# 64-expert stage of a decoder kernel: up-weights of all experts held in SBUF, a block's weights copied by VectorE, weights of later layers loaded later

**Profiler page.** How to read it: one execution, slowest core, us unless ns; L and a number is a source line. 1 busy time by engine, 2 the same in 40 slices (tenths; PEclk the granted TensorE clock), 3 DMA queues, 4 the chain that set the end, 5 groups by cost and what they waited for, 6 DMA issues and landing times. The chain is left out here.

```text
span 2891.4 us, 59552 instructions
## 1 busy us (share of the span) xinstructions
PE 2320.5 (80%) x16940; PEld 1530.6 (53%) x16940; DVE 2080.1 (72%) x6348; ACT 1579.9 (55%) x6701; POOL 1065.2 (37%) x1274
## 2 busy tenths in 40 slices
PE   5999798998998975267705888999868888799845
PEld 3666455556775654257703444666435554466633
DVE  6777799897886767612435766888778888566677
ACT  4777566663333432023305997777447777555557
POOL 4544455430000000773666665554245554000022
PEclk9999899999999976589957999999889999899977
DMA  6400000000000002188920000000000000000000
GB/s 207 157 1 1 23 23 23 22 1 1 1 1 1 1 30 89 52 251 270 287 60 13 1 1 23 16 15 8 1 1 2 2 1 1 22 16 15 8 7 23
DMA packets 94216, 121.14 MB, mean 42 GB/s; under 512 B 15696, under 2 KB 52112, under 8 KB 93712
## 3 DMA queue, kind: packets, MB, share of 16 engines
q1 hardware_dynamic: 76560, 84.87, 9.2%
q0 software_dynamic: 8192, 16.79, 2.0%
q10 hardware_dynamic: 9216, 16.78, 1.6%
HBM read 74.35 MB, written 44.04 MB: 41 GB/s over the span
## 5 line engine op out<-in xcount | busy, mean ns | idle before, releaser
L746 ACT ACTIVATE L0x_probs<-bank,L0x_nmax 128x128 f32<-128x128 f32 x512 | 181.2, 370 | 115.7 <-DVE L0x_nmax L787 115.6
L746 ACT ACTIVATE L3a_probs<-L3a_scored,L3a_nmax 128x128 f32<-128x128 f32 x512 | 198.9, 390 | 77.1 <-POOL L3a_nmax L571 75.7
L746 ACT ACTIVATE L0a_probs<-bank,L0a_nmax 128x128 f32<-128x128 f32 x512 | 181.1, 371 | 75.7 <-DVE L0a_nmax L793 72.2
L746 ACT ACTIVATE L2x_probs<-bank,L2x_nmax 128x128 f32<-128x128 f32 x512 | 181.1, 371 | 69.7 <-DVE L2x_nmax L793 69.0
L2152 ACT ACTIVATE L2a_probs<-bank,L2a_nmax 128x128 f32<-128x128 f32 x512 | 180.0, 424 | 24.2 <-DVE L2a_nmax L2195 20.2
L589 POOL TENSOR_TENSOR L0x_kmask<-L0x_kT,L0x_scaled_mask 128x512 f32<-128x512 f32 x128 | 130.5, 1043 | 147.8 <-DVE L0x_kT L837 110.5
L589 POOL TENSOR_TENSOR L0a_kmask<-L0a_kT,L0a_scaled_mask 128x512 f32<-128x512 f32 x128 | 129.3, 1040 | 132.2 <-DVE L0a_kT L839 100.2
L589 POOL TENSOR_TENSOR L2x_kmask<-L2x_kT,L2x_scaled_mask 128x512 f32<-128x512 f32 x128 | 129.4, 1042 | 110.7 <-DVE L2x_kT L837 94.2
L1402 POOL DMA_INDIRECT L1f_got<-slot_y,L1f_rows x128 | 122.0, 953 | 94.9 <-DMA slot_y<-L1f_y 55.6
L2069 POOL TENSOR_TENSOR L2a_vmask<-L2a_v,L2a_temperature 128x512 f32<-128x512 f32 x128 | 130.9, 1045 | 70.7 <-PE bank L2086 63.9
L617 PE MATMUL bank<-L3a_kmask,L3a_qT 128*128 128x512 f32 x256 | 137.8, 620 | 19.6 <-POOL L3a_kmask L589 18.8
(11 more groups left out here) (678 smaller groups left out, 6871.1 us busy)
## 6 DMA issues: line engine op xcount, KB each, us to landing
slot_x<-zeros SPq DMA_DIRECT2D x64, 256.0 KB, 3.4
L1f_x_in<-slot_x SPq DMA_DIRECT2D x64, 256.0 KB
L1f_w_in<-L_ffn_keys SPq DMA_DIRECT2D x256, 64.0 KB
slot_y<-L1f_y ACTq DMA_DIRECT2D x64, 256.0 KB
L1f_values_w<-L_ffn_values SPq DMA_DIRECT2D x8, 512.0 KB, 6.3
x_res<-x SPq DMA_DIRECT2D x4, 512.0 KB, 5.6
w_L_ffn_W<-L_ffn_W SPq DMA_DIRECT2D x2, 1024.0 KB, 8.7
L0x_ctxT<-ctx_T SPq DMA_DIRECT2D x8, 256.0 KB, 3.1
```

Source lines behind the costliest of these rows:

```text
L746: done = nc.scalar.activation(probs[:, u % 4, batch(c)], src[:, batch(c)], ACT.Exp, bias=nmax[:, b, h:h + 1], accum_out=rsum[:, b, h:h + 1])
```

**Old kernel.**

| what | value |
|---|---|
| time, median of 3 runs | 2901.11 us (2893.4 to 2903.73) |
| the profiled execution's own time | 2893.23 us |
| its span | 2891.4 us |
| PE, DVE, ACT, POOL busy | 80%, 72%, 55%, 37% of the span |
| granted TensorE clock, mean | 0.912 |
| y copied from PSUM, 128x512 (DVE, 64 times) | 689 ns each |
| indirect gathers (POOL, 128) | 953 ns busy each |
| DMA, 1300 to 1350 us | 88% busy, 273 GB/s |
| DMA, 1450 to 1500 us | 20% busy, 55 GB/s |

**Computes.**

```python
def _L1_ffn_ref(x, expert_sel, keys, values):   # keys, values: 64 experts, 128x128 each
    logits = xf @ expert_sel.T
    sel = jax.nn.sigmoid(logits)
    sel_val, sel_idx = jax.lax.top_k(sel, 4)
    gates = gates.at[jnp.arange(N)[:, None], sel_idx].set(sel_val)
    h = jnp.einsum('nd,kde->nke', xf, keys)
    scores = jax.nn.relu(h) * gates[:, :, None]
    out = jnp.einsum('nke,kev->nv', scores, values)
...
x = x + _L1_ffn_ref(_layernorm(x, axis=-1), ...)
```

**Change tried.** The keys of all 64 experts are loaded into SBUF at the start of the stage, beside the values (4 MB more, in 8 parts). SyncE's loop loads only the chunk's rows. VectorE copies the four key matrices of a chunk from there into a ring of three buffers, at addresses that it reads from the table into registers. A row buffer is free again when its rows are turned, no longer when they are multiplied. Seven weights of layers 2 and 3 get their place only after the expert stage, and are loaded by SyncE in the main block of the stage behind it.

```diff
-    loads.append(weight("L3_xattn_Wq", [128, 512]))
-    loads.append(weight("L3_xattn_Wkv", [128, 1024]))
-    loads.append(weight("L3_xattn_Wout", [128, 4, 128]))
...
-    for n, shape in (("L2_ffn_WiT", [128, 8, 128]),
-                     ("L2_ffn_Wo", [128, 8, D]), ("L3_ffn_w1T", [128, 512]), ("L3_ffn_w2T", [128, 512])):
-        loads.append(weight(n, shape))
...
 FIRST_ONLY = (("L0_ffn_W1", [128, 8, 256]), ("L0_ffn_W2", [128, 8, 2, D]))
+LAST_ONLY = (("L2_ffn_WiT", [128, 8, 128]), ("L2_ffn_Wo", [128, 8, D]), ("L3_ffn_w1T", [128, 512]), ("L3_ffn_w2T", [128, 512]),
+             ("L3_xattn_Wq", [128, 512]), ("L3_xattn_Wkv", [128, 1024]), ("L3_xattn_Wout", [128, 4, 128]))
...
     for t, src in p.later:
         sp.dma_start(t[:], src).then_inc(w_in.sem, 16)
-    sp.wait_ge(w_in.sem, 16 * len(p.later))
+    w_in.base += 16 * len(p.later)
+    sp.wait_ge(w_in.sem, w_in.base)
     p.later = []
...
-    LOADS = 8
+    LOADS, K_RING = 8, 3
...
-    loaded = p.plan(**{f"block_loaded_{i}": 16 * (1 + PER_CHUNK) * len(range(i, HALVES * CHUNKS, X_RING)) for i in range(X_RING)})
+    loaded = p.plan(**{f"block_loaded_{i}": 16 * len(range(i, HALVES * CHUNKS, X_RING)) for i in range(X_RING)})
...
-        x_in, w_in = t("x_in", [128, X_RING, GT]), t("w_in", [128, X_RING, PER_CHUNK, 128])
-        values_w = t("values_w", [128, E * 128])
+        x_in, keys = t("x_in", [128, X_RING, GT]), t("keys", [128, K_RING, PER_CHUNK, 128])
+        keys_w, values_w = t("keys_w", [128, E * 128]), t("values_w", [128, E * 128])
...
                 for i in range(LOADS):
                     part = slice(i * E * 128 // LOADS, (i + 1) * E * 128 // LOADS)
+                    sp.dma_start(keys_w[:, part], ins["L1_ffn_keys"][:, part]).then_inc(weights_in.sem, 16)
                     sp.dma_start(values_w[:, part], ins["L1_ffn_values"][:, part]).then_inc(weights_in.sem, 16)
 
                 def load(h, c):
                     n = h * CHUNKS + c
                     sp.dma_start(x_in[:, n % X_RING, :], xs[h][c * 512:(c + 1) * 512, :].rearrange("(p k) d -> p (k d)", k=PER_CHUNK))\
                         .then_inc(loaded[n % X_RING].sem, 16)
-                    sp.load(column, table[0:1, h, PER_CHUNK * c:PER_CHUNK * (c + 1)])
-                    for k in range(PER_CHUNK):
-                        first = sp.snap(column[k], min_val=0, max_val=(E - 1) * 128)
-                        sp.dma_start(w_in[:, n % X_RING, k, :], ins["L1_ffn_keys"][:, ds(first, 128)]).then_inc(loaded[n % X_RING].sem, 16)
 
                 for h in range(HALVES):
-                    sp.wait_ge(*once(table_ready, h + 1))
                     sp.wait_ge(*once(scattered[h], 16 * HB * K))
                     for c in range(CHUNKS):
                         n = h * CHUNKS + c
                         if n >= X_RING:
-                            sp.wait_ge(*once(up_psum, n - X_RING + 1))
+                            sp.wait_ge(*once(turned, n - X_RING + 1))
                         load(h, c)
...
-                    pe.wait_ge(*once(loaded[n % X_RING], 16 * (1 + PER_CHUNK) * (n // X_RING + 1)))
+                    pe.wait_ge(*once(loaded[n % X_RING], 16 * (n // X_RING + 1)))
...
                 def up(n):
                     pe.wait_ge(*once(xT_ready, n + 1))
+                    pe.wait_ge(*once(keys_ready, n + 1))
                     if n >= 2:
                         pe.wait_ge(*once(relu_ready, n - 1))
                     for k in range(PER_CHUNK):
-                        last = mm(H_BANK[n % 2][:, batch(k)], lhsT=w_in[:, n % X_RING, k, :], rhs=xT[:, n % T_RING, batch(k)], start=True, stop=True)
+                        last = mm(H_BANK[n % 2][:, batch(k)], lhsT=keys[:, n % K_RING, k, :], rhs=xT[:, n % T_RING, batch(k)], start=True, stop=True)
                     last.then_inc(up_psum.sem, 1)
...
+                column = [dve.alloc_register(f"{name}_keys_{k}") for k in range(PER_CHUNK)]
+
+                def take_keys(n):
+
+                    if n >= K_RING:
+                        dve.wait_ge(*once(up_psum, n - K_RING + 1))
+                    dve.load(column, table[0:1, n // CHUNKS, PER_CHUNK * (n % CHUNKS):PER_CHUNK * (n % CHUNKS + 1)])
+                    for k in range(PER_CHUNK):
+                        first = dve.snap(column[k], min_val=0, max_val=(E - 1) * 128)
+                        last = v.tensor_copy(keys[:, n % K_RING, k, :], keys_w[:, ds(first, 128)])
+                    last.then_inc(keys_ready.sem, 1)
...
+                dve.wait_ge(*once(table_ready, HALVES))
+                dve.wait_ge(*once(weights_in, 32 * LOADS))
+                for n in range(K_RING - 1):
+                    take_keys(n)
                 for c in range(CHUNKS):
+                    take_keys(c + K_RING - 1)
                     copy_y(c)
                 for c in range(CHUNKS):
+                    if c + K_RING - 1 < CHUNKS:
+                        take_keys(CHUNKS + c + K_RING - 1)
                     copy_y(CHUNKS + c)
                     if c % 2:
                         add_rows(c // 2)
...
         with nc.Block(no_gpsimd_drain=True) as block:
+            @block.sync
+            def _(sp):
+                load_later(p, sp)
...
-        for stage in STAGES[3:]:
+        for stage in STAGES[3:6]:
+            stage(p)
+        place_weights(p, ctx, LAST_ONLY)
+        for stage in STAGES[6:]:
             stage(p)
```

More of the change, by code:

```diff
@@ L1312, in ffn_sigmoid_experts @@
     scattered = p.plan(first_half_scattered=16 * HB * K, second_half_scattered=16 * HB * K)
-    (turned, xT_ready, up_psum, relu_ready, down_psum, y_ready, summed, stored) = p.plan(
-        block_turned=HALVES * CHUNKS, block_xT_ready=HALVES * CHUNKS, block_up_psum=HALVES * CHUNKS,
+    (keys_ready, turned, xT_ready, up_psum, relu_ready, down_psum, y_ready, summed, stored) = p.plan(
+        block_keys_ready=HALVES * CHUNKS, block_turned=HALVES * CHUNKS, block_xT_ready=HALVES * CHUNKS, block_up_psum=HALVES * CHUNKS,
         block_relu_ready=HALVES * CHUNKS, block_down_psum=HALVES * CHUNKS, block_y_ready=HALVES * CHUNKS,
         summed=B * K, y_stored=16 * HALVES * CHUNKS)
-    loaded = p.plan(**{f"block_loaded_{i}": 16 * (1 + PER_CHUNK) * len(range(i, HALVES * CHUNKS, X_RING)) for i in range(X_RING)})
+    loaded = p.plan(**{f"block_loaded_{i}": 16 * len(range(i, HALVES * CHUNKS, X_RING)) for i in range(X_RING)})
     ystored = p.plan(**{f"block_stored_{i}": 16 * HALVES * CHUNKS // Y_RING for i in range(Y_RING)})
     gathered = p.plan(**{f"rows_gathered_{i}": 16 * K * B // G_RING for i in range(G_RING)})
-    prep, weights_in = p.plan(stage_prepared=0, expert_weights_in=16 * LOADS)
+    prep, weights_in = p.plan(stage_prepared=0, expert_weights_in=32 * LOADS)
     T_BANK, H_BANK, R_BANK, Y_BANK = p.bank[0:2], p.bank[2:4], p.bank[4:6], p.bank[6:8]
@@ L1360, in _ @@
             def _(sp):
-                column = [sp.alloc_register(f"{name}_column_{k}") for k in range(PER_CHUNK)]
                 for i in range(LOADS):
                     part = slice(i * E * 128 // LOADS, (i + 1) * E * 128 // LOADS)
+                    sp.dma_start(keys_w[:, part], ins["L1_ffn_keys"][:, part]).then_inc(weights_in.sem, 16)
                     sp.dma_start(values_w[:, part], ins["L1_ffn_values"][:, part]).then_inc(weights_in.sem, 16)
@@ L1490, in _ @@
                 pe.wait_ge(*once(table_ready, HALVES))
-                pe.wait_ge(*once(weights_in, 16 * LOADS))
+                pe.wait_ge(*once(weights_in, 32 * LOADS))
                 N = HALVES * CHUNKS
```

**After the run.** The edit saved 1.0% of the run time.

| | before | after |
|---|---|---|
| time, median | 2898.34 us (2893.4 to 2903.73, 4 runs) | 2867.76 us (2861.24 to 2875.54, 4 runs) |
| ratio after / before | | 0.9895, 95% interval 0.9862 to 0.9928 |
| span of the profiled execution | 2891.4 us | 2868.5 us |
| first transposes of the first, the second half's chunks | 1240.9, 1343.5 us | 1239.4, 1320.6 us |
| last row addition of the stage starts | 1535.2 us | 1508.3 us |

The kernel is 1.05% faster. Between the two traces the expert stage ends 26.9 us earlier; the span is 22.9 us shorter.

A forecast was written before the change was run, and what follows sets the result against it. The prediction took TensorE's waits for each chunk's DMA group, last the keys, to bound the block loop. Saving 22 us in the first half and 10 us in the second, about 31 us off, gave 2871 us, range 2848 to 2894.

The forecast's parts named there:

- the sum: Expert stage's block loop: 22 us saved in the first half, 10 us in the second, about 31 us off.
- TensorE waits for the DMA group, the key reads leave the loop: Block loop: TensorE waits 98.1 us in 53 waits; 16.8 MB of key reads and four issues per chunk leave.
- TensorE alone could go at 2.4 to 2.5 us: Block loop without DMA waits: weight loads per chunk of 0.42 us for transposes, 0.97 us each for up and down.
- First half 32 x (3.2 - 2.5) = 22 us: First half of the block loop: 32 chunks go from 3.2 to 2.5 us each, TensorE staying the limit.
- Second half 2.8 to 3.6 us, say 2.9: Second half's chunks: row additions and statistics add 0.9 us to VectorE's 1.9 to 2.7 us; 10 us saved.
- its bounds: VectorE per chunk: register load at most 0.5 us, four key copies 0.69 to 1.53 us; 1.9 to 2.7 us needed.
- Both lie on the path, since the gathers start when the last chunk is stored: End of expert stage: both halves' savings count, as the second half's 64 gathers (80 us) await its last stored chunk.
- The 4 MB more and the moved weights: nothing: Stage's start and the next stage: the extra key load and moved weights fall where DMA is idle, costing nothing.
- The way to the slower side: Block loop: VectorE's register-address copies make chunks 3.5 and 4.5 us, 50 us more, about 2950 us; slower 0.09.

**Why the prediction was right, and which steps of it missed.**

The prediction was 2871 us in a range of 2848 to 2894; measured were 2867.76 us. It forecast 31 us off, and the medians differ by 30.6 us. The mechanism was the forecast one: TensorE's waits for the chunk's loads went, and the stage got shorter. That the number fits so closely is in part luck. The two traces show 26.9 us for the stage, where the sum had 32; the rest of the 30.6 us lies within the scatter between executions (2893.4 to 2903.73 us for the kernel before), and inside the 26.9 us two errors cancel, as told below.

**The main cause.** TensorE waited in most chunks for the chunk's loads, because SyncE issued five DMAs and a register load for each, and that took 2.9 us at best. The change leaves one DMA. SyncE's queue in the kernel before, where one round follows the other:

```profile
1243.08 1.88 SPq L1374 DMA_DIRECT2D L1f_w_in<-L_ffn_keys  x4
1245.01 0.42 SPq L1369 DMA_DIRECT2D L1f_x_in<-slot_x  x1
1246.03 1.88 SPq L1374 DMA_DIRECT2D L1f_w_in<-L_ffn_keys  x4
1247.96 0.49 SPq L1369 DMA_DIRECT2D L1f_x_in<-slot_x  x1
1248.95 1.90 SPq L1374 DMA_DIRECT2D L1f_w_in<-L_ffn_keys  x4
```

With the same 256 KB of keys in one DMA instead of four, and without the register load, the old kernel ran in 2864.37 us against 2894.63 us (ratio 0.9909); with four DMAs of an eighth of the bytes it still took 2887.0 us (ratio 0.9973). With one key DMA and the register load kept it took 2865.55 us against 2901.46 us (ratio 0.9877). The count of issues made the difference; seven eighths of the bytes were worth 7.6 us, where three of the four key issues were worth 30 to 36 us.

**"TensorE waits for the DMA group, the key reads leave the loop": right, but not decided.** The prediction named both the 16.8 MB of reads and the four issues, and did not say which of them paced the loop. The trace before could have told: SyncE's row loads waited 1.7 us in all for a free buffer, so that its queue was never far ahead, and its rounds took 2.86 to 2.97 us, and others 3.1 to 4.4 us, 3.2 us on average like the chunks. In the long rounds single issues lasted up to 1.7 us. With an eighth of the bytes some still lasted up to 2.4 us, and no run shows what held them. The prediction also read its 98.1 us of waits as if they all lay between chunks; 41.7 us of them are one wait ahead of the first chunk, which the change leaves in place.

The Trainium skill, page "DMA: Bandwidth & Descriptors", section "Measured (HBM→SBUF, 128 partitions, SWDGE, issued from GpSimd)", asks to batch DMAs into 1 MiB or more and calls transfers under 64 KB descriptor-dominated. The runs, whose DMAs SyncE issues, agree with its advice: four DMAs of 64 KB lost to one of 256 KB. What they lost by here was time on the issuing queue, 0.47 us for each; DMAs of 8 KB were no slower than those of 64 KB.

**"TensorE alone could go at 2.4 to 2.5 us": missed by a little.** The first half went at 2.22 us. In the trace after, the two multiplications of a chunk start 0.89 us apart, and the transposes 0.44 us ahead of the first, where the prediction added up the lengths of their weight loads, 0.97 us each. The 0.97 us of one group's record reach past the start of the next.

**"First half 32 x (3.2 - 2.5) = 22 us": right by luck, with a term missing.** From the first to the last chunk of the first half the loop took 69.0 us instead of 99.2 us, 30.2 us less. Then TensorE stood for 10 us, since the rows of the second half were not there: its step from the last chunk of the first half to the first of the second grew from 3.4 us (1340.2 to 1343.5) to 12.2 us (1308.4 to 1320.6). GpSimd scatters those rows until 1315.7 us before and 1316.6 us after, and before, the first half was slow enough to hide it. The prediction put this wait at nothing without a reason. With 1.5 us by which the first chunk started earlier, 30.2 - 8.8 + 1.5 = 22.9 us are left, and by that much the first transposes of the second half moved, from 1343.5 to 1320.6 us. Here is GpSimd after the change, its last scatter and first gather; the last blocks of the first half stand behind TensorE's wait too, so that their stores, and with them the gathers, came late:

```profile
1315.66 0.96 POOL L1381 DMA_INDIRECT slot_x<-L1f_xn_all,L1f_rows  x1 [0.31 <-issue]
1331.33 0.98 POOL L1391 DMA_INDIRECT L1f_got<-slot_y,L1f_rows  x1 [14.71 <-DMA slot_y<-L1f_y]
```

**"Second half 2.8 to 3.6 us, say 2.9": nearly.** It went at 3.03 us (1320.62 to 1414.54 us, 31 steps) and saved 5.7 us, not 10. The sum took VectorE's work to set the pace, and the step that missed is that. The price of VectorE's work was below its bounds: the four copies by register address take 0.67 us and the gap with the register load 0.34 us, so that with the y copy VectorE needs 1.7 us a chunk where 1.9 to 2.7 were allowed, and with half of the additions and statistics 2.6 us. The half lost 25 us against 2.22 us a chunk. About 15 of them are twelve chunks, every second one, that came 1.2 us late: the key copies stand behind the row additions in VectorE's order. 8.9 us went in one step (1333.10 to 1344.17 us), while VectorE waited for the first gathered rows with the next keys and y copies behind that wait, and 1.4 us in the first chunk, where the same multiplications took 1.91 us instead of 1.06. With a fourth key buffer the second half went at 2.69 us and the stage, counted from its first scatter, took 343.4 instead of 354.4 us; without the copies it went at 2.64 us and took 344.6 us. By these traces a buffer more takes back what the copies' place cost, and then GpSimd's 128 gathers, 1.25 us apart at best, set the end.

**"Both lie on the path, since the gathers start when the last chunk is stored": right.** The second group of gathers started at 1425.05 us instead of 1452.39 us, 27.3 us earlier, and the last row addition 26.9 us earlier:

```profile
1410.93 0.98 POOL L1391 DMA_INDIRECT L1f_got<-slot_y,L1f_rows  x1 [0.30 <-issue]
1425.05 0.94 POOL L1391 DMA_INDIRECT L1f_got<-slot_y,L1f_rows  x1 [13.15 <-DMA slot_y<-L1f_y]
```

**"The 4 MB more and the moved weights: nothing": right within what was measured.** The first scatter started at 1153.9 us against 1153.6 us, so the larger load at the start of the stage didn't delay it; the DMA share from 1100 to 1150 us rose from 0.23 to 0.44. With the weights of later layers moved alone the kernel took 2895.19 us against 2894.63 us (ratio 1.0018, 1.0002 to 1.0034), so that a cost of up to 0.3% isn't excluded.

**The way to the slower side** was copies by register address at about 1 us of issue each. They cost 0.67 us for four, with 0.34 us ahead of them.

Not tried: the part of the change that frees a row buffer when its rows are turned, by itself. The old kernel with one key DMA has the gain without it.

**What to carry to other kernels.**

When an engine waits for DMAs in a loop, look at whether the issuing queue waits too. Here the queue waited 1.7 us in all for its consumers and its rounds were as long as the loop's: it was itself the bottleneck, and fewer, larger DMAs helped where fewer bytes hardly did. Before summing what a faster loop gives, look at what must have arrived by then (here the second half's scatters) and at what stands ahead of the new work in its engine's order.

**What the runs showed of the hardware.**

A DMA share of 0.90 at 280 GB/s was no ceiling. With the same bytes in fewer DMAs the same stretch showed 1.08 and 378 GB/s.

On SyncE's queue one DMA issue of 128 pieces of 512 bytes took 0.47 us, and one of 16 such pieces 0.45 us (1.88 and 1.81 us for four): the size hardly mattered.

The key copies, float32 from SBUF to SBUF, ran beside GpSimd's scatters and hardly slowed them. From 1218 to 1314 us a scatter took 963 ns on average and they started 1.269 us apart; before the change it was 958 ns and 1.263 us, in the changed kernel without the copies 958 ns and 1.263 us, and with a fourth key buffer 961 ns and 1.266 us. The old kernel with one key DMA and the register load, which has no copies either, shows 959 ns and 1.265 us, so that at most a few ns of each scatter are due to them. The Trainium skill, page "SBUF — State Buffer", section "🔬 SBUF: two separate sides", warns that such copies lock GpSimd out while it writes descriptors. In this trace, with VectorE copying keys for 0.67 us in every 2.22 us, no more than these few ns can be seen, and the measurement decides for this case.
